# Message pass of a graph network: three coefficient products as one VectorE instruction, with their results in SBUF

**Profile.** One profiled execution on the slowest core, in us unless ns is written; L12 is line 12 of the kernel. 1 busy time (PEld: TensorE's weight loads), 2 busy tenths in 40 slices (PEclk: granted clock), 3 DMA queues, 4 the chain that ended last, 5 costly groups with the idle time before them and its releaser, 6 DMA issues. The chain is left out here.

```text
span 6987.5 us, 135353 instructions
## 1 busy us (share of the span) xinstructions
PE 4489.2 (64%) x26486; PEld 3343.8 (48%) x26486; DVE 5942.4 (85%) x16784; ACT 3901.7 (56%) x13083; POOL 4641.6 (66%) x4814
## 2 busy tenths in 40 slices
PE   4666666666667666666666766742556666666667
PEld 3455555555555445555555555531333333333336
DVE  4678888888888867888888888877889999999996
ACT  5333444444444223334444444446888999999995
POOL 2577777777766157777777776624777777777760
PEclk7788999999999978899999999976999999999999
DMA  5433333333333243333333333323222222222212
GB/s 203 141 106 105 105 105 104 105 104 101 97 95 93 82 135 105 106 105 105 104 104 104 103 97 95 93 78 118 60 59 59 61 60 60 61 61 61 57 50 76
DMA packets 311528, 650.82 MB, mean 93 GB/s; under 512 B 94408, under 2 KB 169687, under 8 KB 309450
## 3 DMA queue, kind: packets, MB, share of 16 engines
q0 software_dynamic: 217104, 581.09, 29.4%
q1 hardware_dynamic: 82394, 48.94, 2.4%
q10 hardware_dynamic: 11232, 12.47, 0.7%
HBM read 571.58 MB, written 70.59 MB: 92 GB/s over the span
## 5 line engine op out<-in xcount | busy, mean ns | idle before, releaser
L823 POOL DMA_INDIRECT e_kv<-kv,e_idx x3126 | 3035.4, 971 | 1071.4 <-issue 896.5
L1456 PE MATMUL m_agg<-m_vals,m_oh 128*128 128x352 f32 x3708 | 1253.6, 475 | 966.3 <-DVE m_vals L1512 966.3
L823 POOL DMA_INDIRECT m_hv<-h_planar,m_idx x1563 | 1477.5, 945 | 516.5 <-issue 452.4
L985 PE MATMUL e_agg<-e_vals,e_ohf 128*128 128x136 f32 x7488 | 1252.0, 306 | 299.5 <-DVE e_vals L1140 294.4
L1456 PEld LDWEIGHTS m_agg<-m_vals,m_oh 128*128 128x128 f32 x3708 | 658.5, 191 | 1561.1 <-issue 1073.7
L985 PEld LDWEIGHTS e_agg<-e_vals,e_ohf 128*128 128x128 f32 x7488 | 1025.1, 202 | 484.9 <-issue 416.4
L1063 ACT ACTIVATE e_qw<-e_q_ps 128x12 f32<-128x12 f32 x1248 | 239.7, 192 | 1703.8 <-DVE e_prod L1123 1688.0
L975 PE MATMUL e_q_ps<-qtab,e_ohT 128*128 x7488 | 1155.0, 295 | 20.6 <-ACT e_ohT L1038 19.9
L964 PE MATMUL e_ohT_ps<-ident_b,e_oh 128*128 128x128 bf16 x3744 | 450.6, 233 | 1047.6 <-DVE e_oh L1108 1045.4
L1108 DVE TENSOR_TENSOR e_oh<-iota_b,dlr 128x384 bf16<-128x384 bf16 x1248 | 697.0, 559 | 426.1 <-issue 378.2
L975 PEld LDWEIGHTS e_q_ps<-qtab,e_ohT 128*128 128x128 f32 x7488 | 1040.6, 207 | 30.6 <-issue 30.4
(11 more groups left out here) (181 smaller groups left out, 5789.8 us busy)
## 6 DMA issues: line engine op xcount, KB each, us to landing
e_kv<-kv,e_idx POOLq DMA_INDIRECT x3126
kv<-n_kvs POOLq DMA_DIRECT2D x28, 896.0 KB, 4.9
m_hv<-h_planar,m_idx POOLq DMA_INDIRECT x1563
n_xin<-x_p SPq DMA_DIRECT2D x28, 448.0 KB, 4.1
skip<-n_kvs POOLq DMA_DIRECT2D x28, 448.0 KB, 5.5
n_sin<-skip SPq DMA_DIRECT2D x28, 448.0 KB, 5.0
slot_coef<-o_co SPq DMA_DIRECT2D x5, 2496.0 KB, 7.4
m_co<-slot_coef ACTq DMA_DIRECT2D x78, 156.0 KB
```

The source lines that it names most:

```text
L823: pool.indirect_dma_start(out=ring[:, s, :], out_offset=None, in_=table, in_offset=bass.IndirectOffsetOnAxis(ap=idx[:, q * RING * C + s:q ...
L985: last = pe.matmul(agg[:, ch % 2, 0:OW], ohf[:, ch % 2, r, :], vals[:, ch % 2, r, :], start=(r == 0), stop=(r == C - 1))
L1456: last = pe.matmul(agg[:, ch % 2, 0:MW], oh[:, ch % 2, r, :], vals[:, ch % 2, r, :], start=(r == 0), stop=(r == C - 1))
```

**Old kernel.**

- measured time, median of 3: 6992.32 us (6990.43 to 6995.46)
- the profiled execution's own time, and its span: 6989.15 us, 6987.5 us
- busy over the span: TensorE, VectorE, ScalarE, GpSimd: 64%, 85%, 56%, 66%
- message pass, first and last start of its products: 4832.9 to 6864.3 us
- 4850 to 5400 us: gathers; VectorE instructions (7 a step); VectorE, GpSimd busy: 440; 1104; 489.07, 415.92 us
- 6000 to 6800 us: gathers; VectorE instructions; VectorE, ScalarE busy: 614; 1752; 776.77, 757.58 us
- the three products L1495: count, busy, mean of one: 1854, 921.9 us, 555 ns

**Task.**

```python
h = jnp.maximum(_layernorm(x, axis=-1), 0.0)
...
x1s = x1[:, a:b].reshape(E, m1, 2 * l1 + 1)      # x1 = h[src]: 32 scalars and 32 vectors
x2s = x2[:, c:d].reshape(E, m2, 2 * l2 + 1)      # x2 = edge_attr: 9 numbers per edge
seg = jnp.einsum('uvw,ijk,eui,evj->ewk', weights[k], _W3J[k], x1s, x2s) * _NORM[k]
out = out.at[:, e:f].add(seg.reshape(E, mo * (2 * lo + 1)))
...
out = jax.ops.segment_sum(summand, j, num_segments=x.shape[0])   # j = dst
```

**Patch.** The three products of a step become one instruction over 3 x 4 x 3 x 32 elements per partition. Its result lies in SBUF as (row, k, i, 32); before, product 0 was in SBUF and products 1 and 2 in PSUM. The two adds read their slices i = 0, 1 and 2 from there with blocks of 32 elements, so that all their operands are in SBUF. VectorE loads the next step's record (chunk, slot and block number) into its registers behind the scalar product, not at the head of the step.

```diff
--- before.py
+++ after.py
@@ -1338,8 +1338,7 @@
         vals = sb("vals", [P, 2, C, MW])
         apart = sb("apart", [P, 2, C, P])
         one = sb("one", [P, 1])
-        prod0 = sb("prod0", [P, 2, C, 4, MUL])
-        prod12 = c.enter_context(nc.psum_tensor("m_prod12", [P, 4, 512], F32))
+        prod = sb("prod", [P, 2, C, 4, 3, MUL])
         co_ps = c.enter_context(nc.psum_tensor("m_co_ps", [P, 2, 512], F32))
         agg = c.enter_context(nc.psum_tensor("m_agg", [P, 2, 512], F32))
         cp = co_ps[:, :, 0:T * NCOEF].rearrange("p q (t k) -> p q t k", k=NCOEF)
@@ -1475,9 +1474,10 @@
                 dve.tensor_tensor(mb, agg[:, ch % 2, 0:MW], mb, ALU.add).then_inc(ad, 1)
 
             def group(m, q, n, chunks):
+                nonlocal upcoming
                 dve.wait_ge(cs, done(m, q, 1, 1))
                 for ch in range(chunks):
-                    word, chunk, first = record(dve, mybir.EngineType.DVE, m, q, ch)
+                    word, chunk, first = upcoming
                     before = None
                     if n or ch >= 2:
                         bm, bq, bc = back(m, q, ch)
@@ -1488,29 +1488,29 @@
                     landed(dve, chunk)
                     s0 = ch * C
                     here = bass.ds(first, C)
-                    for i in range(3):
-
-                        p = prod0[:, ch % 2, :, :, :] if i == 0 else \
-                            prod12[:, 2 * (ch % 2) + i - 1, 0:C * D].rearrange("p (r k u) -> p r k u", r=C, k=4)
-                        dve.tensor_tensor(p, hv[:, here, MUL + i * MUL:MUL + (i + 1) * MUL].unsqueeze(2)
-                                          .to_broadcast((P, C, 4, MUL)),
-                                          cp[:, q, s0:s0 + C, i:12:3].unsqueeze(3).to_broadcast((P, C, 4, MUL)),
-                                          ALU.mult).then_inc(pr, 1)
+                    by_vector = hv[:, here, MUL:4 * MUL].unsqueeze(2).to_broadcast((P, C, 4, 3 * MUL))\
+                        .rearrange("p r k (i u) -> p r k i u", i=3)
+                    by_coef = cp[:, q, s0:s0 + C, 0:12].rearrange("p r (k i) -> p r k i", i=3).unsqueeze(4)\
+                        .to_broadcast((P, C, 4, 3, MUL))
+                    dve.tensor_tensor(prod[:, ch % 2, :, :, :, :], by_vector, by_coef, ALU.mult).then_inc(pr, 1)
 
                     dve.tensor_tensor(vals[:, ch % 2, 0:C - 1, D:D + 96].rearrange("p r (k u) -> p r k u", k=3),
                                       hv[:, bass.ds(first, C - 1), 0:MUL].unsqueeze(2)
                                       .to_broadcast((P, C - 1, 3, MUL)),
                                       cp[:, q, s0:s0 + C - 1, 9:12].unsqueeze(3).to_broadcast((P, C - 1, 3, MUL)),
                                       ALU.mult).then_inc(a1, 1)
-                    out = vals[:, ch % 2, :, D + 96:MW]
-                    flat = lambda i: prod12[:, 2 * (ch % 2) + i, 0:C * D].rearrange("p (r w) -> p r w", r=C)
-                    dve.wait_ge(pr, done(m, q, 3 * NCH, 3 * ch + 3))
-                    dve.tensor_tensor(out, prod0[:, ch % 2, :, :, :].rearrange("p r k u -> p r (k u)"), flat(0), ALU.add).then_inc(p01, 1)
+                    upcoming = record(dve, mybir.EngineType.DVE, *((m, q, ch + 1) if ch + 1 < NCH else
+                                                                   (m, 1, 0) if q == 0 else (m + 1, 0, 0)))
+                    out = vals[:, ch % 2, :, D + 96:MW].rearrange("p r (k u) -> p r k u", k=4)
+                    flat = lambda i: prod[:, ch % 2, :, :, i, :]
+                    dve.wait_ge(pr, done(m, q, NCH, ch + 1))
+                    dve.tensor_tensor(out, flat(0), flat(1), ALU.add).then_inc(p01, 1)
                     if before:
                         add_sums(*before, col)
                     dve.wait_ge(p01, done(m, q, NCH, ch + 1))
-                    dve.tensor_tensor(out, out, flat(1), ALU.add).then_inc(rd, 1)
-
+                    dve.tensor_tensor(out, out, flat(2), ALU.add).then_inc(rd, 1)
+
+            upcoming = record(dve, mybir.EngineType.DVE, 0, 0, 0)
             whole(dve, group)
             for ch in (LAST - 2, LAST - 1):
                 word, _, _ = record(dve, mybir.EngineType.DVE, G // 2 - 1, 1, ch + 2)
```

**Estimate beforehand.** The prediction took GpSimd's gathers to bound the message pass while edges per node are many, and VectorE's step towards the end; 15 us less and 31 us more summed to +16 us, giving 7008 us, range 6972 to 7045.

**Effect.** Run time went up by 0.54%.

The changed kernel takes 7031.47 us (median of 5 runs, 7028.46 to 7033.27), the kernel before 6993.51 us beside it: ratio 1.0054, 95% interval 1.0041 to 1.0067. It is slower by 38 us.

The account below looks back on a forecast made before the run.

Parts of the forecast that it names:

- the first term: VectorE's step in the message pass: 0.05 us less per step over some 310 steps, 15 us less.
- the second term: Message-pass gathers slowed by adds with two SBUF operands: 33 ns per gather over 930 pace-setting gathers, 31 us more.
- The 26 ns: Gap between gathers in the attention passes (971 ns, two-SBUF-operand VectorE instructions present) and the message pass (945 ns, none).
- The strongest way to the other side: 26 ns has another cause; message-pass gathers stay at 1.25 us, 0.05 us per step remains: 6977 us; faster by over 0.2%: 0.27.

**Why the prediction was right in its direction and wrong in both of its terms.**

The main cause is this: the adds now have two operands in SBUF, and a gather that begins while such an add runs is held until close to the add's end. With everything else of the change kept and a PSUM operand in both adds, the kernel took 6934.3 us, against 7031.5 us for the change: 97 us, which outweigh the 57 us that the shorter step brings over the kernel before (6991.7 us beside it). The mean gather went from 945 to 1029 ns with the change, and was 946 ns in that kernel.

- **Who sets the pace.** The prediction said that gathers bound the early part, at 1.25 us each, and VectorE's step of 3.16 us the late part. This held in the kernel before, and it is why the change could lose at all: GpSimd's gathers were close behind VectorE everywhere, and once they took 1.36 us each from start to start (588 in 800 us), they bound the whole message pass.
- **The length of the product.** 1.35 us was estimated for 1152 elements in one instruction, from one of 896 elements; it took 1.35 us, where three took 1.49 us.
- **The gain was put at 15 us, 0.05 us per step: the first term that failed.** The prediction took most of the gain to be eaten by a wait for TensorE: the matmuls ended at 6004.61 and VectorE's sum into the table, which it said needs their result, started at 6004.70. The sum doesn't need that result. In step `ch` the code adds the sums of step `ch - 2`, so this one reads the matmuls of 5999.44, which ended 3.2 us before it. These are rows of the kernel before, from its timeline:

```profile
5999.44 2.01 PE L1456 MATMUL m_agg<-m_vals,m_oh 128*128 128x352 f32 x6 [1.15 <-DVE m_vals L1512]
...
6004.23 0.54 DVE L1508 TENSOR_TENSOR m_vals<-m_prod 128x384 f32<-128x384 f32 x1
...
6004.70 0.51 DVE L1475 TENSOR_TENSOR mtab<-m_agg,mtab 128x352 f32 x1
```

  The sum follows the first add by 0.46 to 0.47 us, as it does in every step: nothing holds it. Over the whole message pass VectorE sat idle ahead of this sum once, for 1.8 us, before and after the change alike. So nearly all of the shorter step could be had: it fell from 3.16 to 2.90 us, by about 0.13 us for the merged product and as much again for the record load, which the prediction had put at 0.07 us. With the gathers left alone this was worth 57 us: 32 us with the merged product alone, 25 us more with the early record.
- **The loss was put at 31 us, 33 ns over 930 gathers: the second term.** The mechanism was the right one, and the size was three times too small. It measured 84 ns over all 1563 gathers, and 97 us of time. The 26 ns that it started from have the same cause. In the attention passes of the kernel before, the median gather took 949 ns and the longest 1337 ns. Of the 379 gathers that began while L1108 ran, with over 0.13 us of it left (559 ns, two operands in SBUF), 285 took over 1.0 us. Of the 716 that so began in L1123 or L1140 (543 and 545 ns, one operand in PSUM) none took over 0.96 us.
- **Why the loss was three times the estimate.** Scaling the 26 ns of the attention passes by how long the adds run treats the meetings of gather and add as chance, and they aren't. By an estimate from the trace, a gather is held if it begins in the first 0.42 us of an add, by half of that on average; with two adds in each of 618 steps, over the 2073 us of the message pass, chance alone would make 53 ns per gather. Adds with two SBUF operands cost 84 ns per gather with the whole change, 41 ns with the record loaded at the head of the step, and 31 ns with nothing but the place of the products changed. With the three products placed in SBUF and nothing else changed, the step stayed near 3.16 us, the mean gather was 976 ns and the kernel took 7014.8 us (ratio 1.0033). With the whole change the step is 2.90 us. A gather held from the start of an add takes 1.65 us from start to start and a free one 1.25 us, together 2.90 us as well, so in stretches every second gather meets the same add again: three held ones in its trace, at 6510.18, 6513.08 and 6515.99, are 2.90 us apart, and 126 of its 408 held gathers follow the held one before them by 2.85 to 2.95 us. They meet at the costliest place: 213 of the 408 began in the first 0.05 us of an add. With the record loaded at the head again the step was 3.04 us, the mean gather 986 ns and the time 6988.6 us, level with the kernel before (ratio 1.0004). A slower step made a faster kernel. That the meeting of the two periods is the reason is shown by the order of the starts in the traces and by this one shift of the period; other steps between 2.90 and 3.16 us were not tried.
- **The sum.** The two terms, -15 and +31 us, gave +16 us. Measured were -57 and +97 us, with +38 us as the result: both terms were too small, one by a factor of four and one by a factor of three, and by luck these two misses left the sign right and the time, 7031 us, inside the range of 6972 to 7045 us. The strongest way to the other side, gathers that stay at 1.25 us, did not come true, but it was underpriced: it gave 6977 us, and the kernel in which the gathers did stay so took 6934.3 us.

The Trainium skill, "SBUF — State Buffer", section "SBUF: two separate sides", states that a VectorE instruction with two SBUF inputs and a GpSimd operation that reads SBUF lock each other out, the first one for its whole length. The trace agrees for a gather that comes second. It doesn't for an add that comes second: the adds take 0.551 and 0.549 us in the mean with the change, though 816 of the 1236 begin while a gather of 0.94 us or more is under way. Only 30 took over 0.565 us (0.62 us at the most), and these all began within 0.03 us of the start of a gather. Here the measurement decides: gather and add get in each other's way only at the first moment of the gather.

**What to carry to other kernels.**

Before two operands of a VectorE instruction are both put into SBUF beside a stream of indirect gathers, price it at the start of each gather: the hold is the rest of the add, and how often it strikes depends on how the two periods fit. Where gathers and steps are nearly level, a faster step can be worth less than nothing; one operand in PSUM kept the gathers at 0.946 us here. And before a wait is read out of two rows that lie close in time, look up in the code which step's result each instruction reads, and whether the engine sat idle ahead of it at all: here the row that seemed to wait read a result 3.2 us old.

**What the runs showed of the hardware that was not expected.**

- The length of a held gather follows from where it starts. Over the message pass of the changed kernel, a gather that began 0.05 to 0.35 us after the start of an add with two SBUF operands took 0.945 us plus the rest of the add less 0.13 us (1.27, 1.17 and 1.07 us on average for starts 0.1, 0.2 and 0.3 us in). Some 250 gathers of the kernel before that began 0.05 to 0.35 us into an add with a PSUM operand took 0.945 us in the mean and 0.957 us at the most. The 76 gathers that began 0.05 to 0.15 us before an add took 0.943 to 0.948 us.
- The two engines pay unequally. With the change the first of the two adds went from 545 to 551 ns and the second from 541 to 549 ns:

```profile
L1507 DVE TENSOR_TENSOR m_vals<-m_prod 128x384 f32<-128x384 f32 x618 | 340.5, 551 | 0.0
...
L1511 DVE TENSOR_TENSOR m_vals<-m_vals,m_prod 128x384 f32<-128x384 f32 x618 | 339.5, 549 | 0.1
```
